# Conditioned experts on one core: a second group leaves PSUM unweighed, GpSimd waits for three tiles, the gates turn one unit later

## The chip, the cores and the metric

One core of a Trainium2 chip runs the kernel. The metric is the time of the device in microseconds for one execution; where several runs are given it is their median. Engines: PE is TensorE, DVE VectorE, ACT ScalarE, POOL GpSimd, SP the queue that issues most transfers. Matmuls read SBUF and write the eight banks of PSUM; GpSimd works on SBUF alone.

## The reference

Two sequences of 512 tokens with 128 features pass through a conditioned layer of experts, and the result is turned by two angles.

```
h = layernorm(x) * ln_g + ln_b                       # over the features
h = (h - mean_t) * rsqrt(var_t + 1e-8)               # over the 512 tokens of a sequence
gamma, beta = subject network(subject_ids)           # small matmuls, softplus
h = h * gamma + beta
probs = softmax(h @ router_w); gates, idx = top_2(probs); gates /= gates.sum(-1)
hid  = relu(h @ exp_w1[e] + exp_b1[e])               # 8 experts, 128 -> 512
eout = hid @ exp_w2[e] + exp_b2[e]                   # 512 -> 128
y = sum_e eout * combine[:, e]                       # two experts of a token have a weight
out = rotate(x + y, theta, phi)                      # pairs of features
```

## The kernel before

**Units and groups.** Everything lies with features on the partitions and 512 tokens in a row. A group is one expert with one sequence, 16 in all; a unit is a quarter (128 columns) of a group's hidden layer, 64 in all. The order of the groups is in `group_parts`: experts 0, 1, 2 with sequence 0, the same with sequence 1, expert 3 with both, then experts 4 to 7 with sequence 0 and again with sequence 1. Each f32 operand is split into a rounded high part and the low rest, so that a product is three matmuls: high x high, low weights x high, high weights x low (`high_passes` and `low_pass` for the first product, `second_product` for the second). A unit is thus three matmuls of 512 columns into one of the `z_ps` banks and three into an `o_ps` bank, in which the four units of a group are summed.

**What each engine does for a unit.** ScalarE writes `hid_hi` (L626) and then the rounded-off activation back into the bank (L628). DVE subtracts the two to `hid_lo` (`split_unit`, L884). The second product of a unit comes three units behind its first (four up to unit 8). DVE takes a finished group out of PSUM with its bias and its gates (`weigh_group`, L909), and GpSimd adds it to `y_sum` (`add_group`, L487). GpSimd also makes most of the split weights: a copy to `w_hi` (L387), a subtraction to `w_lo` (L400). Every engine has its order written out by hand; a wait holds all that stands behind it on that engine.

**The start.** The first four units run pass by pass over four banks (`first_high_passes`). The fifth unit, of expert 1, uses a bank of the second products (`fifth_unit`): two passes with `w_hi` and one with `w_lo` of expert 1, whose first half GpSimd subtracts in `split_low(1, 0)`. Meanwhile DVE normalises the four token tiles of sequence 1 (`normalise(1)`, L715), each of which TensorE transposes (`transpose_tokens`, L997).

**The gates.** Behind unit 11 TensorE computes the router's logits. DVE turns and ranks them between the units 9 to 13 and writes `combine` (L872). TensorE transposes it behind unit `COMBINE_T_AT`, into the bank of group 0, which DVE has evacuated with its bias alone (`evacuate_first`, L890). ScalarE copies it to SBUF (L637), SP stores it in DRAM and loads it again as rows that are the same on all partitions: six loads for the first six groups, then one for each expert from 3 on. Group 0 is then weighed in SBUF (`weigh_first`, L896), and the table `FIRST_WEIGHED` says behind which unit each of the first five groups is weighed.

**The sines.** GpSimd reduces the angles in ten small operations (`sine_arguments`, L421 to L430); ScalarE takes the sines behind unit 28. The waits of the PSUM banks stand at a group's first unit in `second_product`.

Of the kernel before, what the change touches and what calls it, by code (L numbers as in the profile page):

```python
# [6 lines left out]
ALU = mybir.AluOpType  # L7
# [7 lines left out]
P = 128  # L15
B = 2
T = 512
TT = T // P
E = 8
FF = 512  # L20
FC = FF // P
# [15 lines left out]
NO = 4  # L37
# [4 lines left out]
H_READY = (2, 3)  # L42
LOGITS_AT = 11
ROUTE_AT = 9
EVACUATE_AT = 8
STATS_AT = 0
TIME_AT = 1
TIME_RSTD_AT = 2
# [3 lines left out]
H_AT = 5  # L52
PREFILL = 4
EXP_AT = 12
COMBINE_T_AT = 16
MASKS_AT = 14
SINES_AT = 7 * FC
SWAP_AT = UNITS - 12
HALVES = (slice(0, T // 2), slice(T // 2, T))
HIGH_BY_DVE = 3  # L60
FIRST_WEIGHED = {19: 0, 20: 1, 21: 2, 23: 3, 24: 4}
AHEAD_TO = 8
WEIGH_AT = 2

# [22 lines left out]
def group_parts(g):  # L87

    if g < GP:
        return g % FIRST, g // FIRST  # L90
    if g >= GL:
        return E - LAST + (g - GL) % LAST, (g - GL) // LAST
    return FIRST + (g - GP) // B, (g - GP) % B
# [15 lines left out]
def conditioned_experts_kernel(nc, x_tokens, x_features, subject_ids, theta, phi, params, exp_w, out):  # L109
# [3 lines left out]
    with ctx:  # L113
# [3 lines left out]
        def sem(name):  # L117
            return ctx.enter_context(nc.semaphore(name))
# [135 lines left out]
        router_ready = sem("router_ready")  # L254
        logits_ready = sem("logits_ready")
        logits_turned = sem("logits_turned")
        first_evacuated = sem("first_evacuated")
        shifted_ready = sem("shifted_ready")
        e_prob_ready = sem("e_prob_ready")
        rank_ready = sem("rank_ready")  # L260
# [85 lines left out]
        def _(pool):  # L346
# [56 lines left out]
            def split_expert(e):  # L403
                pool.wait_ge(w_loaded[e], 16)
                for half in range(2):
                    copy_high(e, half)
                    split_low(e, half)
# [84 lines left out]
            copy_high(0, 0)  # L492
            split_low(0, 0)
            split_low(0, 1)
            split_low(1, 0)
            pool.wait_ge(xn_by_dve, B * TT)
            copy_high(1, 1)
            split_low(1, 1)
            split_expert(2)
# [13 lines left out]
            split_expert(3)  # L513
            pool.wait_ge(combine_ready, 1)
            split_expert(4)
            add_group(0)
            add_group(1)
            split_expert(5)
            add_group(2)
            add_group(3)  # L520
            sine_arguments()
            add_group(4)
            add_group(5)
            split_expert(6)
# [149 lines left out]
        def _(dve):  # L674
# [209 lines left out]
                nc.vector.tensor_tensor(hid_lo[u % NH][:, :], hid, hid_hi[u % NH][:, :].bitcast(F32),  # L884
                                        ALU.subtract).then_inc(lo_ready, 1)

            def evacuate_first():

                dve.wait_ge(unit_done, FC)
                nc.vector.tensor_scalar(weighted[0][:, :], o_ps[0], b2_cols[:, 0:1], None, ALU.add)\  # L890
                    .then_inc(first_evacuated, 1)

            def weigh_first():
                dve.wait_ge(cb_loaded[0], 16)
                dve.wait_ge(first_evacuated, 1)
                nc.vector.tensor_tensor(weighted[0][:, :], weighted[0][:, :], combine_all[:, 0, 0:T], ALU.mult)\  # L896
                    .then_inc(weighted_ready, 1)

            def weigh_group(g):
# [13 lines left out]
            for u in range(SCALED):  # L913
                split_unit(u)
                if u == STATS_AT:
                    time_stats(1)
                elif u == TIME_AT:
                    halved = half_variance(1)
                    mean_offset(1)
                elif u == ROOT_AT:  # L920
                    rooted = root(1, halved)
                elif u == AFFINE_AT:
                    gamma_column(1)
                    affine(1, rooted)
                elif u == HIGH_AT:
                    dve.wait_ge(affine_ready, 4)
                    affine_of(h_hi[:, 1], xn_t[1], 1, h_hi_ready)
                elif u == H_AT:
                    affine_of(h_all[:, 1], xn_t[1], 1, h_ready)
                if u == EVACUATE_AT:  # L930
                    evacuate_first()
                elif u == ROUTE_AT:
                    turn_logits()
                    shift_logits()
                elif u == ROUTE_AT + 1:
                    first_choice()
                elif u == ROUTE_AT + 2:
                    second_largest()
                elif u == ROUTE_AT + 3:
                    second_choice()  # L940
                elif u == ROUTE_AT + 4:
                    combine_weights()
                elif u == MASKS_AT:
                    feature_masks()
                if FIRST_WEIGHED.get(u) == 0:
                    weigh_first()
                elif u in FIRST_WEIGHED:
                    weigh_group(FIRST_WEIGHED[u])
                elif u % FC == WEIGH_AT and u // FC > 5:
                    weigh_group(u // FC - 1)  # L950
                elif u == SWAP_AT:
                    dve.wait_ge(y_added, FIRST_DONE)
                    nc.vector.stream_shuffle(swapped[:, :], y_sum[:, 0, :], [p ^ 1 for p in range(32)])\
                        .then_inc(swap_ready, 1)
                    dve.wait_ge(factors_ready, 1)
                    nc.vector.tensor_scalar(turned[:, :], y_sum[:, 0, :], feat[:, 8, 0:1], None, ALU.mult)\
                        .then_inc(turn_ready, 1)
                elif u == SWAP_AT + 1:
                    dve.wait_ge(swap_ready, 1)
                    dve.wait_ge(turn_ready, 1)  # L960
                    nc.vector.scalar_tensor_tensor(out_sb[:, 0, :], swapped[:, :], feat[:, 7, 0:1], turned[:, :],
                                                   ALU.mult, ALU.add).then_inc(first_out_ready, 1)
# [29 lines left out]
        def _(pe):  # L992
            def mm(o, l, r, start=True, stop=True):
                return nc.tensor.matmul(o, l, r, start=start, stop=stop)  # L994
# [81 lines left out]
            def fifth_unit():  # L1076

                e, cols = group_parts(PREFILL // FC)[0], slice(0, P)
                z = z_of(PREFILL)
                pe.wait_ge(h_ready, H_READY[0])  # L1080
                pe.wait_ge(w_hi_by_act, 2)
                mm(z, w_hi[e][:, cols], h_hi[:, 0], True, False)
                mm(z, w_hi[e][:, cols], h_lo[:, 0], False, False)
                pe.wait_ge(w_lo_ready, 2 * e + 1)
                mm(z, w_lo[e][:, cols], h_hi[:, 0], False, True).then_inc(z_ready, 1)

            def second_product(u):

                g, c = u // FC, u % FC
                e, b = group_parts(g)  # L1090
                if c == 0:
                    if g < FIRST or g >= GP and b == 0:
                        pe.wait_ge(w_lo_ready, 2 * e + 2)
                    if g > NO:
                        pe.wait_ge(weighted_ready, g - NO + 1)
                    elif g == NO:
                        pe.wait_ge(first_evacuated, 1)
                        pe.wait_ge(combine_t_ready, 1)
                    elif g == 0:
                        pe.wait_ge(h_ready, H_READY[0])  # L1100
                    elif g == 1:
                        pe.wait_ge(lo_ready, PREFILL + 1)
                    elif g == 2:
                        pe.wait_ge(h_ready, H_READY[1])
                    elif g == 3:
                        pe.wait_ge(logits_turned, 1)
                o = o_ps[g % NO]
                cols = slice(FF + c * P, FF + (c + 1) * P)
                hi, lo = w_hi[e][:, cols], w_lo[e][:, cols]
                if high_on_dve(u):  # L1110
                    pe.wait_ge(hi_by_dve, highs_by_dve(u))
                else:
                    pe.wait_ge(hi_by_act, highs_by_act(u))
                mm(o, hi, hid_hi[u % NH][:, :], c == 0, False)
                mm(o, lo, hid_hi[u % NH][:, :], False, False)
                pe.wait_ge(lo_ready, u + 1)
                mm(o, hi, hid_lo[u % NH][:, :], False, c == FC - 1).then_inc(unit_done, 1)
# [31 lines left out]

            def combine_transpose():  # L1150
                pe.wait_ge(combine_ready, 1)
                pe.wait_ge(first_evacuated, 1)
                transposed(combine_ps[0:E * B * TT, 0:P], combine[:, :, :].rearrange("p e j -> p (e j)"))\
                    .then_inc(combine_t_ps, 1)

# [3 lines left out]
            fifth_unit()  # L1159
            transpose_tokens(1, range(TT))  # L1160
            second_product(0)
            for u in range(PREFILL + 1, UNITS):
                high_passes(u)
                low_pass(u)
                if u == LOGITS_AT:
                    logits()
                if u <= AHEAD_TO:
                    second_product(u - LEAD - 1)
                if u >= AHEAD_TO:
                    if u - LEAD < SCALED:  # L1170
                        second_product(u - LEAD)
                    else:
                        last_product(u - LEAD)
                if u == COMBINE_T_AT:
                    combine_transpose()
# [48 lines left out]
```

## Time and profile before

| what | value |
|---|---|
| runs | 109.04, 105.98, 110.4 us (median 109.04) |
| the profiled execution | 106.14 us, span 104.3 us |
| granted TensorE clock | 0.998 |
| PE, DVE, ACT, POOL busy | 96%, 78%, 78%, 71% |
| the chain that ended last | PE 85%, DVE 9%, issue 2%, ACT 1% |
| HBM | 9.80 MB read, 99 GB/s over the span |

The span runs from the first to the last instruction of the profiled execution; its time is 1.84 us longer. All times in rows are microseconds from the span's start, unless marked ns. The ends of matmuls are modelled, so the step from one start to the next tells more than a duration: 128x512 matmuls in a stream start about 0.23 us apart, each row gives 0.39 for its length.

### The profile page before, as it was taken

Reading aid. Unit: us, or ns where it says so; the run is one execution under the profiler, and the core shown is the slowest. Engines: PE = TensorE matmul, PEld = TensorE weight load, DVE = VectorE, ACT = ScalarE, POOL = GpSimd, SP = SyncE. Lnnn points to the kernel's source line nnn. Section 1 sums busy time; section 2 is a strip of 40 time slices with the busy share of each in tenths; the row PEclk is TensorE's granted clock in tenths of the full one; section 3 lists DMA queues with packets and bytes.
Section 4 is the critical chain, followed back from the end, with each engine's and each line's share of the span. In section 5 each row is a group of like instructions: output and inputs, shape, how many; then the busy total and the mean of one; then the engine's idle time right before and its main releaser. Section 6 shows DMA issues by size and latency. Waiting matters only on the chain.

```text
span 104.3 us, 1602 instructions
## 1 busy us (share of the span) xinstructions
PE 100.2 (96%) x456; PEld 78.9 (76%) x456; DVE 80.9 (78%) x181; ACT 81.3 (78%) x146; POOL 73.8 (71%) x111
## 2 busy tenths in 40 slices
PE   6999899999999999999999999999999999999990
PEld 2354767888887788888888888888888888888980
DVE  1689999998699958987918894959687759979950
ACT  4137899999799889999799969796969699983231
POOL 6879369949600863999789999798998999804310
PEclk9999999999999999999999999999999999999999
DMA  2898999100000038999400000000000000200003
GB/s 76 224 350 241 415 419 366 60 6 0 3 0 0 13 100 257 273 406 423 157 3 0 0 0 3 0 0 0 6 0 0 0 0 0 101 3 0 0 0 101
DMA packets 4232, 10.44 MB, mean 100 GB/s; under 512 B 576, under 2 KB 1408, under 8 KB 4224
## 3 DMA queue, kind: packets, MB, share of 16 engines
q1 hardware_dynamic: 3968, 10.22, 27.6%
q10 hardware_dynamic: 192, 0.13, 0.4%
q0 software_dynamic: 64, 0.00, 0.4%
q8 instruction: 3, 0.05, 0.2%
q14 instruction: 5, 0.04, 0.1%
HBM read 9.80 MB, written 0.56 MB: 99 GB/s over the span
## 4 chain that ended last, share of the span: by engine, by line
PE 85%; DVE 9%; issue 2%; ACT 1%; DVEq 0%
PE z_ps L994 44%; PE o_all L994 41%; DVE hid_lo L884 2%; PE o_all L997 1%; DVE red L828 1%; DVE t_stats L723 1%; DVE mask L831 1%; DVE logits_sb L838 1%; ACT h_hi L573 1%; DVE pick L831 0%; DVE logits_t L836 0%; ACT out_sb L666 0%; ACT out_sb L668 0%; DVE combine L872 0%; DVE t_s L739 0%
## 5 line engine op out<-in xcount | busy, mean ns | idle before, releaser
L884 DVE TENSOR_TENSOR hid_lo<-z_ps,hid_hi 128x512 fp32r<-128x512 f32 x59 | 40.2, 688 | 12.8 <-ACT z_ps L628 12.1
L626 ACT ACTIVATE hid_hi<-z_ps,packed 128x512 fp32r<-128x512 f32 x52 | 36.4, 700 | 8.8 <-PE z_ps L994 5.5
L628 ACT ACTIVATE z_ps<-z_ps,packed 128x512 f32<-128x512 f32 x59 | 39.2, 667 | 0.7
L994 PE MATMUL z_ps<-h_hi,w_hi 128*128 128x512 f32 x63 | 24.2, 392 | 0.4 <-ACT h_hi L573 0.4
L994 PE MATMUL z_ps<-h_hi,w_lo 128*128 128x512 f32 x63 | 24.1, 389 | 0.0
L994 PE MATMUL z_ps<-h_lo,w_hi 128*128 128x512 f32 x63 | 24.1, 389 | 0.0
L994 PE MATMUL o_all<-hid_lo,w_hi 128*128 128x512 f32 x60 | 23.5, 392 | 0.0
L994 PE MATMUL o_all<-hid_hi,w_hi 128*128 128x512 f32 x60 | 23.4, 391 | 0.0
L994 PE MATMUL o_all<-hid_hi,w_lo 128*128 128x512 f32 x60 | 23.3, 389 | 0.0
L400 POOL TENSOR_TENSOR w_lo<-w_raw,w_hi 128x512 fp32r<-128x512 f32 x16 | 20.7, 1291 | 3.0 <-ACT w_hi L606 1.8
L487 POOL TENSOR_TENSOR y_sum<-y_sum,weighted 128x512 f32<-128x512 f32 x14 | 18.1, 1294 | 5.9 <-DVE weighted L896 2.6
L387 POOL CAST w_hi<-w_raw 128x512 fp32r<-128x512 f32 x14 | 8.6, 612 | 8.0 <-DVE combine L872 6.6
L994 PEld LDWEIGHTS z_ps<-h_hi,w_hi 128*128 128x128 f32 x63 | 11.8, 188 | 3.2 <-issue 0.9
L994 PEld LDWEIGHTS z_ps<-h_hi,w_lo 128*128 128x128 f32 x63 | 11.8, 188 | 2.5
L994 PEld LDWEIGHTS z_ps<-h_lo,w_hi 128*128 128x128 f32 x63 | 11.8, 188 | 2.5
L994 PEld LDWEIGHTS o_all<-hid_lo,w_hi 128*128 128x128 f32 x60 | 11.3, 188 | 2.8 <-DVE hid_lo L884 0.5
L994 PEld LDWEIGHTS o_all<-hid_hi,w_lo 128*128 128x128 f32 x60 | 11.3, 188 | 2.3
L994 PEld LDWEIGHTS o_all<-hid_hi,w_hi 128*128 128x128 f32 x60 | 11.3, 188 | 2.3
L909 DVE SCALAR_TENSOR_TENSOR weighted<-o_all,packed,combine_all 128x512 f32<-128x512 f32 x14 | 10.4, 743 | 0.0
L994 PE MATMUL z_ps<-zeros 128*128 128x512 bf16 (+2 forms) x25 | 7.4, 436 | 1.0 <-DVE zeros L801 1.0
L661 ACT ACTIVATE hid_hi<-z_ps 128x512 fp32r<-128x512 f32 x4 | 2.4, 598 | 3.8 <-DVE z_ps L968 3.8
L994 PEld LDWEIGHTS z_ps<-zeros 128*128 128x128 bf16 x25 | 2.3, 112 | 3.5 <-issue 1.7
(167 smaller groups left out, 100.8 us busy)
## 6 DMA issues: line engine op xcount, KB each, us to landing
w_raw<-exp_w_dram SPq DMA_DIRECT2D x8, 512.0 KB, 10.2
combine_all<-combine_dram SPq DMA_DIRECT2D x5, 512.0 KB, 8.7
combine_all<-combine_dram SPq DMA_DIRECT2D x6, 256.0 KB, 4.9
y_sum<-x_features_dram SPq DMA_DIRECT2D x1, 512.0 KB, 9.3
x_tok<-x_tokens_dram SPq DMA_DIRECT2D x2, 128.0 KB, 2.3
x_tok<-x_tokens_dram SPq DMA_DIRECT2D x1, 256.0 KB, 5.2
out_dram<-out_sb SPq DMA_DIRECT2D x1, 256.0 KB, 2.0
packed<-params_dram SPq DMA_DIRECT2D x1, 248.0 KB, 4.3
```

The source lines that it names most:

```text
L387: nc.gpsimd.tensor_copy(w_hi[e][:, cols], w_raw[:, e, cols]).then_inc(w_hi_by_pool, 1)
L400: nc.gpsimd.tensor_tensor(w_lo[e][:, cols], w_raw[:, e, cols], w_hi[e][:, cols].bitcast(F32), ALU.subtract).then_inc(w_lo_ready, 1)
L487: nc.gpsimd.tensor_tensor(y_sum[:, b, :], y_sum[:, b, :], weighted[g % NT][:, :], ALU.add)\
L573: nc.scalar.activation(out_half, xn_t[0][:, half, :], ACT.Identity, scale=t_s[:, 0, SCALE:SCALE + 1], bias=t_s[:, 0, BIAS:BIAS + 1]).then_ ...
L626: nc.scalar.activation(hid_hi[u % NH][:, :], z_of(u), ACT.Relu, bias=bias)\
L628: nc.scalar.activation(z_of(u), z_of(u), ACT.Relu, bias=bias)\
L661: nc.scalar.activation(hid_hi[u % NH][:, :], z_of(u), ACT.Relu).then_inc(hi_by_act, 1)
L723: n = step(nc.vector.bn_stats(t_stats[:, b, half, :], xn_t[b][:, half, :]))
L828: settle(nc.vector.tensor_reduce(red[:, m, :], src[:, :, :], axis=AX_X, op=op))
L884: nc.vector.tensor_tensor(hid_lo[u % NH][:, :], hid, hid_hi[u % NH][:, :].bitcast(F32), ALU.subtract).then_inc(lo_ready, 1)
L909: nc.vector.scalar_tensor_tensor(weighted[g % NT][:, :], o_ps[g % NO], b2_cols[:, e:e + 1], combine_all[:, e, b * T:(b + 1) * T], ALU.add, ...
L994: return nc.tensor.matmul(o, l, r, start=start, stop=stop)
```

## The change

Nothing of what is computed changes. Six edits of order:
- `split_low(1, 0)` on GpSimd waits until seven of the eight token tiles are normalised. The wait for all eight, which stood behind it, goes.
- The `w_lo` pass of the fifth unit leaves `fifth_unit` and comes behind the transposes and `second_product(0)`.
- The transpose of the gates comes behind unit 17 instead of 16, and with it ScalarE's copy.
- Group 1 too is evacuated with its bias alone, behind unit 15, and weighed in SBUF later; `second_product(20)` waits for that evacuation and no longer for a weighing.
- The first five groups are weighed behind the units 20, 21, 23, 24, 25 instead of 19, 20, 21, 23, 24.
- The sines' arguments come ahead of the first `add_group` instead of behind the fourth.

```diff
-EVACUATE_AT = 8
+EVACUATE_AT = (8, 15)
-COMBINE_T_AT = 16
+COMBINE_T_AT = 17
-FIRST_WEIGHED = {19: 0, 20: 1, 21: 2, 23: 3, 24: 4}
+FIRST_WEIGHED = {20: 0, 21: 1, 23: 2, 24: 3, 25: 4}
...
             split_low(0, 1)
+            pool.wait_ge(xn_by_dve, B * TT - 1)
             split_low(1, 0)
-            pool.wait_ge(xn_by_dve, B * TT)
             copy_high(1, 1)
...
             split_expert(4)
+            sine_arguments()
             add_group(0)
             add_group(1)
             split_expert(5)
             add_group(2)
             add_group(3)
-            sine_arguments()
...
+            def evacuate(g):
+
+                dve.wait_ge(unit_done, (g + 1) * FC)
+                nc.vector.tensor_scalar(weighted[g][:, :], o_ps[g], b2_cols[:, g:g + 1], None, ALU.add)\
+                    .then_inc(evacuated, 1)
+
+            def weigh_evacuated(g):
+                dve.wait_ge(cb_loaded[g], 16)
+                dve.wait_ge(evacuated, g + 1)
+                nc.vector.tensor_tensor(weighted[g][:, :], weighted[g][:, :], combine_all[:, g, 0:T], ALU.mult)\
+                    .then_inc(weighted_ready, 1)
...
+            def fifth_unit_low_weights():
+                e = group_parts(PREFILL // FC)[0]
                 pe.wait_ge(w_lo_ready, 2 * e + 1)
-                mm(z, w_lo[e][:, cols], h_hi[:, 0], False, True).then_inc(z_ready, 1)
+                mm(z_of(PREFILL), w_lo[e][:, 0:P], h_hi[:, 0], False, True).then_inc(z_ready, 1)
...
-                    if g > NO:
+                    if g == NO + 1:
+                        pe.wait_ge(evacuated, 2)
+                    elif g > NO:
                         pe.wait_ge(weighted_ready, g - NO + 1)
...
             transpose_tokens(1, range(TT))
             second_product(0)
+            fifth_unit_low_weights()
```

TensorE's order at the fifth unit (`o_all` holds all four `o_ps` banks; the pass with `w_lo1` is the fifth unit's low-weight pass, the rows with `hid_hi0` and `hid_lo0` are `second_product(0)`):

```order
 L994 MATMUL o_all<-h_hi,w_hi1 128x512
 L994 MATMUL o_all<-h_lo,w_hi1 128x512
-L994 MATMUL o_all<-h_hi,w_lo1 128x512
 L997 MATMUL o_all<-ident,xn_tok 128x128 x4
 L994 MATMUL o_all<-hid_hi0,w_hi0 128x512
 L994 MATMUL o_all<-hid_hi0,w_lo0 128x512
 L994 MATMUL o_all<-hid_lo0,w_hi0 128x512
+L994 MATMUL o_all<-h_hi,w_lo1 128x512
 L994 MATMUL z_ps0<-h_hi,w_hi1 128x512
```

The pass moves past four transposes and three matmuls, and stands directly ahead of unit 5.

DVE's order from the split of unit 15 on (L884 is `split_unit`, L890 an evacuation, L896 a weighing in SBUF, L909 one out of PSUM):

```order
 L884 TENSOR_TENSOR hid_lo3<-z_ps2,hid_hi3 128x512
+L890 TENSOR_SCALAR weighted1<-o_all,packed 128x512
 L884 TENSOR_TENSOR hid_lo0<-z_ps3,hid_hi0 128x512
 L884 TENSOR_TENSOR hid_lo1<-z_ps0,hid_hi1 128x512
 L884 TENSOR_TENSOR hid_lo2<-z_ps1,hid_hi2 128x512
 L884 TENSOR_TENSOR hid_lo3<-z_ps2,hid_hi3 128x512
+L884 TENSOR_TENSOR hid_lo0<-z_ps3,hid_hi0 128x512
 L896 TENSOR_TENSOR weighted0<-weighted0,combine_all 128x512
-L884 TENSOR_TENSOR hid_lo0<-z_ps3,hid_hi0 128x512
-L909 SCALAR_TENSOR_TENSOR weighted1<-o_all,packed,combine_all 128x512
 L884 TENSOR_TENSOR hid_lo1<-z_ps0,hid_hi1 128x512
+L896 TENSOR_TENSOR weighted1<-weighted1,combine_all 128x512
```

An evacuation is new behind unit 15; the weighing of group 0 moves past the split of unit 20, and that of group 1 past the split of unit 21 and becomes one of two SBUF tiles.

## Rows read from the trace of the kernel before

**Rows 1.** The page, part 1: busy us (share of the span) xinstructions of each engine
```profile
PE 100.2 (96%) x456; PEld 78.9 (76%) x456; DVE 80.9 (78%) x181; ACT 81.3 (78%) x146; POOL 73.8 (71%) x111
```

**Rows 2.** The chain of waits in order of time: start us, us, what
```profile
33.98 0.28 DVE combine L872
...
35.99 0.68 PE z_ps L994 x3
```

**Rows 3.** TensorE's timeline, 13.7 to 17.4 (start us, us, instruction, idle before)
```profile
13.78 0.39 PE L994 MATMUL o_all<-h_lo,w_hi 128*128 128x512 f32 x1
14.12 0.50 PE L994 MATMUL o_all<-h_hi,w_lo 128*128 128x512 f32 x1
14.46 0.84 PE L997 MATMUL o_all<-ident,xn_tok 128*128 128x128 f32 x4
...
15.61 0.46 PE L994 MATMUL o_all<-hid_lo,w_hi 128*128 128x512 f32 x1
15.91 0.40 PE L994 MATMUL z_ps<-h_hi,w_hi 128*128 128x512 f32 x1
...
17.05 0.49 PE L994 MATMUL o_all<-hid_lo,w_hi 128*128 128x512 f32 x1
17.38 0.40 PE L994 MATMUL z_ps<-h_hi,w_hi 128*128 128x512 f32 x1
```

**Rows 4.** DVE's instructions on tile `xn_tok`, 12 to 16: duration ns min/median/max
```profile
L715 DVE TENSOR_SCALAR xn_tok<-x_tok,mean_var,tok_s x4: 333/334/1229, 12.9 to 14.6; 128x128 f32<-128x128 f32 x4
```

**Rows 5.** GpSimd's timeline, 12.7 to 17
```profile
12.77 1.29 POOL L400 TENSOR_TENSOR w_lo<-w_raw,w_hi 128x512 fp32r<-128x512 f32 x1 [1.82 <-ACT w_hi L606]
14.98 0.61 POOL L387 CAST w_hi<-w_raw 128x512 fp32r<-128x512 f32 x1 [0.92 <-DVE xn_tok L715]
15.67 1.30 POOL L400 TENSOR_TENSOR w_lo<-w_raw,w_hi 128x512 fp32r<-128x512 f32 x1
```

**Rows 6.** DVE's timeline, 12.9 to 21.8
```profile
12.92 2.00 DVE L715 TENSOR_SCALAR xn_tok<-x_tok,mean_var,tok_s 128x128 f32<-128x128 f32 x4
14.84 0.68 DVE L884 TENSOR_TENSOR hid_lo<-z_ps,hid_hi 128x512 fp32r<-128x512 f32 x1
...
21.07 0.68 DVE L884 TENSOR_TENSOR hid_lo<-z_ps,hid_hi 128x512 fp32r<-128x512 f32 x1
```

**Rows 7.** ScalarE's timeline, at unit 0 and at its first wait for TensorE
```profile
13.66 0.65 ACT L628 ACTIVATE z_ps<-z_ps,packed 128x512 f32<-128x512 f32 x1
...
28.14 0.69 ACT L626 ACTIVATE hid_hi<-z_ps,packed 128x512 fp32r<-128x512 f32 x1 [0.59 <-PE z_ps L994]
```

**Rows 8.** TensorE's timeline, at unit 5's second product and at the gates
```profile
21.97 0.40 PE L994 MATMUL o_all<-hid_lo,w_hi 128*128 128x512 f32 x1
...
33.83 0.39 PE L994 MATMUL o_all<-hid_lo,w_hi 128*128 128x512 f32 x1
...
34.68 0.39 PE L994 MATMUL z_ps<-h_hi,w_lo 128*128 128x512 f32 x1
```

**Rows 9.** DVE's timeline: an evacuation, units 15 to 17, weighing of group 0
```profile
24.71 0.74 DVE L890 TENSOR_SCALAR weighted<-o_all,packed 128x512 f32<-128x512 f32 x1
...
35.23 2.06 DVE L884 TENSOR_TENSOR hid_lo<-z_ps,hid_hi 128x512 fp32r<-128x512 f32 x3
...
40.08 0.69 DVE L896 TENSOR_TENSOR weighted<-weighted,combine_all 128x512 f32<-128x512 f32 x1
```

**Rows 10.** ScalarE's timeline: the copy of the gates, the first sine
```profile
34.73 0.26 ACT L637 COPY combine_t<-o_all 64x128 f32<-64x128 f32 x1
...
52.97 0.20 ACT L642 ACTIVATE ang<-ang 128x4 f32<-128x4 f32 x1
```

**Rows 11.** GpSimd's timeline: groups 0 and 1 added, sines' arguments first and last
```profile
40.85 2.73 POOL L487 TENSOR_TENSOR y_sum<-y_sum,weighted 128x512 f32<-128x512 f32 x2 [2.62 <-DVE weighted L896]
...
50.04 0.20 POOL L421 TENSOR_SCALAR ang<-angles 128x4 f32<-128x4 f32 x1
...
52.74 0.20 POOL L430 TENSOR_SCALAR ang<-ang 128x4 f32<-128x4 f32 x1
```

More of the change, by code:

```diff
@@ L256, in conditioned_experts_kernel @@
         logits_turned = sem("logits_turned")
-        first_evacuated = sem("first_evacuated")
+        evacuated = sem("evacuated")
         shifted_ready = sem("shifted_ready")
@@ L885, in split_unit @@
                                         ALU.subtract).then_inc(lo_ready, 1)
[L887 to L896, printed above, removed]
+            def evacuate(g):
[6 more added lines that the diff above has]
+                nc.vector.tensor_tensor(weighted[g][:, :], weighted[g][:, :], combine_all[:, g, 0:T], ALU.mult)\
                     .then_inc(weighted_ready, 1)
@@ L929, in _ @@
                     affine_of(h_all[:, 1], xn_t[1], 1, h_ready)
-                if u == EVACUATE_AT:
-                    evacuate_first()
+                if u in EVACUATE_AT:
+                    evacuate(EVACUATE_AT.index(u))
                 elif u == ROUTE_AT:
@@ L944, in _ @@
                     feature_masks()
-                if FIRST_WEIGHED.get(u) == 0:
-                    weigh_first()
+                if FIRST_WEIGHED.get(u) in (0, 1):
+                    weigh_evacuated(FIRST_WEIGHED[u])
                 elif u in FIRST_WEIGHED:
@@ L1093, in second_product @@
                         pe.wait_ge(w_lo_ready, 2 * e + 2)
-                    if g > NO:
+                    if g == NO + 1:
+                        pe.wait_ge(evacuated, 2)
+                    elif g > NO:
                         pe.wait_ge(weighted_ready, g - NO + 1)
                     elif g == NO:
-                        pe.wait_ge(first_evacuated, 1)
+                        pe.wait_ge(evacuated, 1)
                         pe.wait_ge(combine_t_ready, 1)
@@ L1151, in combine_transpose @@
                 pe.wait_ge(combine_ready, 1)
-                pe.wait_ge(first_evacuated, 1)
+                pe.wait_ge(evacuated, 1)
                 transposed(combine_ps[0:E * B * TT, 0:P], combine[:, :, :].rearrange("p e j -> p (e j)"))\
```

## The prediction

> **What bounds the kernel now.** I read the busy shares first [rows 1]: TensorE is busy 96% of the span, every other engine 71 to 78%. So only TensorE's gaps can be won. The chain of waits says where they are [rows 2]: from 35.99 us on it is matmuls alone, three per 0.68 us (0.227 each), up to the last products; the combine weights (DVE, 33.98) stand in front of them. I therefore read TensorE's starts and looked for steps over 0.23 us. Between 13.7 and 36 us there are four places.
> - The fifth unit's low-weight pass starts 0.34 after the pass ahead of it (13.78, 14.12), and the transposes start 0.34 after that [rows 3]. It waited for GpSimd's subtraction, 12.77 to 14.06 [rows 5].
> - The transposes then go at the pace at which DVE normalises the tokens. Four tiles take 2.00 us [rows 6], although three of them take 0.333 and one 1.229 [rows 4]: the long one starts at 12.92, under that GpSimd subtraction, and ends with it.
> - `second_product(0)` waits for `hid_lo` of unit 0 (DVE, from 14.84 [rows 6]): its low pass is at 15.61 and the next matmul 0.30 later. The same happens at 17.05 to 17.38 (0.33) with unit 1 [rows 3].
> - The transpose of the gates stands between the matmul at 33.83 and unit 17, whose second matmul is at 34.68 [rows 8].
>
> **The sum is made against the profiled execution:** span 104.3, time 106.14, so 1.84 lie around the span. It is near the fastest of the runs shown (105.98, 109.04, 110.4); their median is 2.9 above it. The scatter of these three is larger than anything below.
>
> **Part 1: GpSimd holds still for three tiles, the low-weight pass comes behind `second_product(0)`.**
> - DVE: the tiles start at 12.92 with nothing of GpSimd beside them. Behind the long one, which ends at 14.15, the three short ones end 0.26 apart, at 14.92 the last. Without a long one the ends are 13.25, 13.51, 13.77 and 14.03: the last tile 0.9 earlier.
> - Unit 0's `hid_lo` can't use all of that: ScalarE writes its input from 13.66 to 14.31 [rows 7]. DVE starts it at 14.31 instead of 14.84, 0.53 earlier.
> - TensorE: behind 13.78 the transposes follow at 14.01 with no low weights to wait for and all tiles there in time; 4 x 0.11 to 14.45. The two high passes follow, and the low one waits for `hid_lo`: 15.61 - 0.53 = 15.08.
> - Then the low-weight pass. When GpSimd's subtraction starts is shown by no row. By the wait it can start at 13.84 (0.06 behind its releaser, as at 14.98 behind 14.92 [rows 5, 6]) and end at 15.13. But DVE's fourth tile then runs (13.69 to 14.03), and [rows 4] show that such a tile and such a subtraction don't run side by side. If GpSimd is the one that waits, it runs from 14.03 to 15.32, and the pass starts at 15.38. I take this end: in the only case that the rows hold, the one that came second waited (GpSimd from 12.77, the tile from 12.92), and here the second is GpSimd. As before, the matmul behind a pass that was held by its weights comes 0.34 later: unit 5 at 15.72 instead of 15.91, 0.19 won. With the other end nothing holds the pass, and it and unit 5 follow at 15.38 and 15.61 or sooner: 0.30 and the 0.10 of the next point, 0.40 in all.
> - At unit 1's `hid_lo` (0.53 earlier as well) the step of 0.33 becomes 0.23: 0.10 more with the first end. **Part 1: 0.29 (0 to 0.40).**
>
> The Trainium skill, page "SBUF — State Buffer", section "Who interferes with whom", says that the pair of ports shared by VectorE and GpSimd goes to whichever issues first, for its whole instruction, and the other is blocked; [rows 4] agree, 1.229 against 0.333. By that rule part 1 is 0.29, without it 0.40.
>
> What follows must keep the 0.29. ScalarE works without a gap until 28.14, where it first waits for TensorE [rows 7], so DVE's lead melts from 0.53 to about 0.2 by unit 5. The tightest pair is there: `hid_lo` 5 is ready at 21.75 (21.07 + 0.68 [rows 6]) and used at 21.97 [rows 8], 0.22 of room. After: ready about 21.53, used 21.68; it just holds. GpSimd's queue moves by 0.35 (its next copy 15.32 instead of 14.98); that is made up in its wait for batch 1's `h`, and no weight is needed that soon. Cost nothing.
>
> **Part 2: the gates' transpose one unit later.** Undisturbed, unit 17 would start at 33.83 + 0.23 = 34.06 and its second matmul at 34.29; it is at 34.68, so 0.39 are lost now. One unit (1.36) later the gates have been ready for over 1 us, also when everything is 0.3 earlier, because DVE's routing starts from TensorE's logits. What stays is a transpose in a running stream, 0.06 to 0.11 by the step of the four transposes. **Part 2: 0.30 (0.25 to 0.35).**
>
> **What is later for it, and its cover.** The need is counted from 34.68 [rows 8]: unit u from 17 on starts at 34.45 + 1.36 (u - 17), the second product of unit u - 3 comes 0.68 behind, its low pass 1.13 behind; all of it 0.59 earlier after the change.
> - ScalarE's copy of the gates goes behind unit 17: from 34.73-34.99 [rows 10] to about 35.8-36.07, 1.07 later; so is the store and every broadcast load. `second_product(16)`, which needs the copy, comes at about 37.3: 1.2 of cover.
> - The first broadcast was there by 40.08 [rows 9], so by 41.15 now. DVE asks for it behind unit 20 at about 40.7: it waits up to 0.4, with unit 21 queued behind; unit 21's `hid_lo` is used at about 44.5 and would be ready at 42.4. Covered by 2.
> - Group 1 is evacuated too: 0.74 [rows 9] behind unit 15, where DVE is behind already (three units in a row from 35.23 [rows 9]). Unit 16 is ready at 36.8 instead of 36.5, used at about 37.7. Covered. It frees `o_all`'s second bank, so `second_product(20)` no longer waits for a weighing; group 6's bank needs the weighing behind DVE's unit 23, which TensorE wants in the row of its unit 26, and the bank one unit (1.36) later; a weighing takes 0.74.
> - That makes the weighing of group 1 a product of two SBUF tiles, like the 0.69 at 40.08, which ran while GpSimd was idle (until 40.85 [rows 11]). Now GpSimd adds group 0 (1.3 each, 2.73 for two [rows 11]) just then, and by [rows 4] DVE may wait up to 1.3 for it. Unit 22's `hid_lo` is then ready at 44.5, used at 45.9: 1.4 of cover left.
> - The sines' arguments: ten small operations, 50.04 to 52.94 [rows 11], move into GpSimd's wait before group 0. ScalarE's sine starts at 52.97 now [rows 10], just behind them; 0.6 earlier it would have waited 0.5 for them, which TensorE's cover would have hidden as well. Worth 0, and GpSimd is some 2 us further on at its sixth split.
>
> **Sum:** 0.29 + 0.30 = 0.59. Nothing behind 36 us changes its step. 106.14 - 0.6 = **105.5 us**, span 103.7.
>
> **The rivals.**
> - *Both in full* (0.40 + 0.35): GpSimd gets in before the fourth tile's end, 105.4. For: the wait asks for three tiles only. Against: [rows 4].
> - *The early gain is given back.* ScalarE is full until 28 us and the room at unit 5 is 0.15 by my own count; if TensorE waits there again, only part 2 remains: 106.14 - 0.30 = 105.8.
> - *The gates' gain isn't there*, because the transpose inside the stream costs as much as now, or the late copy holds `second_product(16)`: 106.14 - 0.29 = 105.85.
> - *Slower: the low weights come too late.* They were ahead of the transposes and had 0.11 of delay; now TensorE stands behind them in order. The place is the weight load behind `second_product(0)`; both gains are used up if the subtraction ends later than about 15.95, that is, starts later than 14.65. If DVE's work on unit 0 (14.31, 0.68) held GpSimd as the tile does, it would end at 15.0 + 1.3 = 16.3: unit 5 at 16.65, 0.74 lost, 0.10 and 0.30 regained: 106.5. Against: GpSimd's subtraction at 15.67 takes the same 1.30 [rows 5] beside DVE's unit 1 (that one reads PSUM and one SBUF tile).
> - *Slower: the broadcasts.* If the first lands not at 41.1 but after about 43.9, DVE's queue holds TensorE, microsecond for microsecond. From 106.2 up to 108.
>
> **Numbers.** Forecast 0.50; both in full 0.15; early gain back 0.13; no gain at the gates 0.09; low weights late 0.09; broadcasts late 0.04. By mechanism the time lies between 105.3 and 106.5. The runs shown scatter from 0.2 below to 4.3 above the profiled one, and the same cut taken from their median gives 108.4, so the range is 104.9 to 108.9. About 2% is what a measurement of this kernel can tell from no change; every case but the last lies inside it (0.6% forecast). Chances: within 2% 0.83; faster 0.12, which is scatter alone, since no case gives 2.1 us; slower 0.05, from the broadcasts and scatter.
>
> **What would show it.** DVE's four tiles take about 1.1 us in all, none over 0.45; GpSimd's subtraction starts near 14.03; unit 5's first pass is at 15.7 and unit 6's at 17.1; no step over 0.35 near 33.5 to 36; the copy of the gates near 35.8; the second two-SBUF weighing longer than 0.69 without a gap on TensorE. I am wrong if unit 5 starts after 15.91, if TensorE shows a new gap at units 5 to 9 or 20 to 24, or if its step behind 36 us is no longer 0.68 per three.

## The result and the profile after

| | before | changed |
|---|---|---|
| median of 14 runs, us | 106.26 | 105.73 |
| span of the profiled execution, us | 104.3 | 103.9 |
| ratio, with its 95% interval | | 0.9948 [0.9932, 0.9964] |

The change gains 0.55 us of 106.26 by the ratio (0.4 to 0.7). The forecast was 0.6 from the profiled execution, 105.5 us, within 2%. Some executions of the same program, those profiled of e2, e5, e7 and e8 among them, begin their products near 13.6 us instead of 10.5 to 10.9 and end some 3 to 4 us later; the ratios leave them out, all but that of e8, which has no others.

TensorE is as busy as it was [rows 1]. All rows below have the columns of the rows above; the page's part 1 of the changed kernel:

```profile
PE 99.8 (96%) x456; PEld 79.1 (76%) x456; DVE 81.3 (78%) x182; ACT 81.3 (78%) x146; POOL 74.0 (71%) x111
```

The start, answering to [rows 3]. TensorE's timeline of the changed kernel:

```profile
13.84 0.39 PE L994 MATMUL o_all<-h_lo,w_hi 128*128 128x512 f32 x1
14.07 0.60 PE L997 MATMUL o_all<-ident,xn_tok 128*128 128x128 f32 x4
...
15.14 0.50 PE L994 MATMUL o_all<-hid_lo,w_hi 128*128 128x512 f32 x1
15.47 0.39 PE L994 MATMUL o_all<-h_hi,w_lo 128*128 128x512 f32 x1
15.70 0.40 PE L994 MATMUL z_ps<-h_hi,w_hi 128*128 128x512 f32 x1
...
16.86 0.39 PE L994 MATMUL o_all<-hid_lo,w_hi 128*128 128x512 f32 x1
17.08 0.39 PE L994 MATMUL z_ps<-h_hi,w_hi 128*128 128x512 f32 x1
```

The two traces differ by 0.07 us before any edit acts: unit 0's first matmul is at 10.71 before and 10.78 here. Where I compare traces I therefore count from that matmul. The transposes follow the fifth unit's second pass in step; unit 5 comes 4.92 behind the first matmul instead of 5.20, unit 6 6.30 instead of 6.67. The next three views say why: the tiles (answering to [rows 4]), GpSimd [rows 5] and DVE [rows 6] of the changed kernel.

```profile
L715 DVE TENSOR_SCALAR xn_tok<-x_tok,mean_var,tok_s x4: 340/342/345, 13.0 to 13.8; 128x128 f32<-128x128 f32 x4
```

```profile
13.92 1.32 POOL L400 TENSOR_TENSOR w_lo<-w_raw,w_hi 128x512 fp32r<-128x512 f32 x1 [2.90 <-DVE xn_tok L715]
15.19 0.61 POOL L387 CAST w_hi<-w_raw 128x512 fp32r<-128x512 f32 x1
```

```profile
12.98 1.12 DVE L715 TENSOR_SCALAR xn_tok<-x_tok,mean_var,tok_s 128x128 f32<-128x128 f32 x4
14.39 0.69 DVE L884 TENSOR_TENSOR hid_lo<-z_ps,hid_hi 128x512 fp32r<-128x512 f32 x1 [0.29 <-ACT z_ps L628]
```

No tile is long any more, and DVE now waits 0.29 us for ScalarE's half of unit 0. Further on there is one new step, at unit 5's low half (TensorE's matmuls, then its weight loads), where the kernel before had none (its matmul at 21.97 [rows 8] and the next one):

```profile
22.20 0.39 PE L994 MATMUL z_ps<-h_hi,w_hi 128*128 128x512 f32 x1
```

The changed kernel:

```profile
21.65 0.50 PE L994 MATMUL o_all<-hid_lo,w_hi 128*128 128x512 f32 x1
21.99 0.40 PE L994 MATMUL z_ps<-h_hi,w_hi 128*128 128x512 f32 x1
```

```profile
21.65 0.19 PEld L994 LDWEIGHTS o_all<-hid_lo,w_hi 128*128 128x128 f32 x1 [0.28 <-DVE hid_lo L884]
```

0.34 instead of 0.23: 0.11 lost. At unit 12 the lead over the kernel before is 0.25 (16.30 instead of 16.55, counted from the first matmul).

The gates, answering to [rows 8] as well: the transpose stands in the stream, and only the second matmul behind it shows its price, 0.57 us behind the 35.01 pass instead of the 0.46 of two steps. In the kernel before it was 0.85 (33.83 to 34.68).

```profile
35.01 0.39 PE L994 MATMUL o_all<-hid_lo,w_hi 128*128 128x512 f32 x1
35.24 0.27 PE L997 MATMUL o_all<-ident,combine 128*64 128x128 f32 x1
35.26 0.48 PE L994 MATMUL z_ps<-h_hi,w_hi 128*128 128x512 f32 x1
35.58 0.39 PE L994 MATMUL z_ps<-h_hi,w_lo 128*128 128x512 f32 x1
```

What moved, in the changed kernel: the copy of the gates comes later and ScalarE's first sine 0.56 earlier [rows 10]; DVE's two weighings from SBUF [rows 9] and GpSimd's first adds [rows 11] come later.

```profile
35.91 0.26 ACT L637 COPY combine_t<-o_all 64x128 f32<-64x128 f32 x1
...
52.41 0.20 ACT L642 ACTIVATE ang<-ang 128x4 f32<-128x4 f32 x1
```

```profile
41.13 0.69 DVE L896 TENSOR_TENSOR weighted<-weighted,combine_all 128x512 f32<-128x512 f32 x1 [0.19 <-DMA combine_all<-combine_dram]
...
42.34 1.42 DVE L896 TENSOR_TENSOR weighted<-weighted,combine_all 128x512 f32<-128x512 f32 x1
```

```profile
41.91 1.30 POOL L487 TENSOR_TENSOR y_sum<-y_sum,weighted 128x512 f32<-128x512 f32 x1 [0.81 <-DVE weighted L896]
43.83 1.29 POOL L487 TENSOR_TENSOR y_sum<-y_sum,weighted 128x512 f32<-128x512 f32 x1 [0.63 <-DVE weighted L896]
```

DVE waited 0.19 for the broadcast, and its second product of two SBUF tiles took 1.42 beside GpSimd's add, 0.69 alone. TensorE shows no step there.

### The profile page after: what moved, and what is told of

The parts are those of the page before. It is cut to its first block, busy times and chain, and to the rows that moved or that the text cites. A ratio compares the mean times of both kernels' runs of the same rounds, so it can differ in the third digit from the quotient of the medians.

```text
span 103.9 us, 1604 instructions
## 1 busy us (share of the span) xinstructions
PE 99.8 (96%) x456; PEld 79.1 (76%) x456; DVE 81.3 (78%) x182; ACT 81.3 (78%) x146; POOL 74.0 (71%) x111
## 4 chain that ended last, share of the span: by engine, by line
PE 93%; DVE 3%; ACT 1%; issue 1%; DVEq 0%
PE z_ps L994 47%; PE o_all L994 45%; PE o_all L997 1%; DVE t_stats L723 1%; ACT h_hi L573 1%; ACT out_sb L666 0%; ACT out_sb L668 0%; DVE t_s L773 0%; DVE t_s L739 0%; DVE t_mv L725 0%; DVE t_s L749 0%; DVE t_s L731 0%; DVE t_s L741 0%; DVE t_s L747 0%; DVE t_s L766 0%
## 5 line engine op out<-in xcount | busy, mean ns | idle before, releaser
L884 DVE TENSOR_TENSOR hid_lo<-z_ps,hid_hi 128x512 fp32r<-128x512 f32 x59 | 40.2, 688 | 12.6 <-ACT z_ps L628 11.9
L909 DVE SCALAR_TENSOR_TENSOR weighted<-o_all,packed,combine_all 128x512 f32<-128x512 f32 x13 | 9.7, 742 | 0.0
```

Of the source, the lines that this page charges most:

```text
L909: nc.vector.scalar_tensor_tensor(weighted[g % NT][:, :], o_ps[g % NO], b2_cols[:, e:e + 1], combine_all[:, e, b * T:(b + 1) * T], ALU.add, ...
```

## The experiments

The table has, for all kernels but e2, e5, e7 and e8, the starts counted from unit 0's first matmul, in us, from one trace each. "Rotation" is the first matmul with `rot`, the last place where all work on one track.

| kernel | unit 5 | unit 6 | unit 12 | rotation | ratio to before, 95% |
|---|---|---|---|---|---|
| before | 5.20 | 6.67 | 16.55 | 88.52 | |
| changed | 4.92 | 6.30 | 16.30 | 87.99 | 0.9948 [0.9932, 0.9964] |
| e1, early part alone | 4.94 | 6.33 | 16.32 | 88.33 | 0.9982 [0.9957, 1.0006] |
| e2b, gates alone | 5.21 | 6.68 | 16.60 | 88.35 | 0.9979 [0.9958, 1.0000] |
| e3, no stillness | 5.43 | 6.79 | 16.59 | 88.27 | 0.9993 [0.9971, 1.0015] |
| e4, pass in its old place | 5.98 | 7.36 | 17.16 | 88.82 | 1.0023 [1.0000, 1.0046] |
| e5b, all four tiles | 5.07 | 6.46 | 16.31 | 87.98 | 0.9959 [0.9935, 0.9982] |
| e6, two tiles | 5.50 | 6.89 | 16.69 | 88.40 | 0.9978 [0.9953, 1.0002] |
| e8b, sines late | 4.94 | 6.30 | 16.31 | 89.71 | 1.0107 [1.0067, 1.0147] |
| e9, gamma early | 4.96 | 6.32 | 16.25 | 87.93 | 0.9925 [0.9898, 0.9952] |

**The two parts apart.** e1 is the kernel before with the first two edits:

```diff
+            pool.wait_ge(xn_by_dve, B * TT - 1)
             split_low(1, 0)
-            pool.wait_ge(xn_by_dve, B * TT)
...
             second_product(0)
+            fifth_unit_low_weights()
```

> The kernel before with the early part alone: GpSimd waits for three tiles, the fifth unit's low-weight pass stands behind second_product(0). My theory: TensorE's lead over the kernel before is 0.37 us at unit 6 and 0.26 from unit 6's second group of products on (0.11 is lost at hid_lo of unit 5), and the stall at the gates stays 0.39 as before, since DVE's routing moves with TensorE. Time 0.26 below the kernel before, ratio about 0.9975. Rival (the whole gain comes from the gates and the early lead is swallowed by DVE's queue): the last products start where they did, ratio 1.000. Rival (the early lead also helps the gates, because DVE gets ahead): the gates' stall shrinks below 0.3 and the ratio is 0.996 or less.

Measured: leads of 0.34 at unit 6 and 0.23 at unit 12, but 0.19 at the rotation. The gates' loss grew a little; TensorE's timeline of e1:

```profile
33.42 0.39 PE L994 MATMUL o_all<-hid_lo,w_hi 128*128 128x512 f32 x1
33.94 0.30 PE L997 MATMUL o_all<-ident,combine 128*64 128x128 f32 x1
...
34.31 0.39 PE L994 MATMUL z_ps<-h_hi,w_lo 128*128 128x512 f32 x1
```

From the pass ahead of the transpose to the second matmul behind it 0.89 us go by, 0.85 in the kernel before: DVE's routing did not follow the whole lead (`combine` starts 0.19 earlier, from the first matmul, TensorE's unit 16 0.23). My size was 0.26, neither rival held. e2 and e2b are the changed kernel with these two edits undone:

```diff
-            pool.wait_ge(xn_by_dve, B * TT - 1)
             split_low(1, 0)
+            pool.wait_ge(xn_by_dve, B * TT)
...
             fifth_unit()
+            fifth_unit_low_weights()
             transpose_tokens(1, range(TT))
             second_product(0)
-            fifth_unit_low_weights()
```

> The changed kernel with the early part undone (GpSimd's wait and the low-weight pass as before), so gates one unit later, two groups evacuated, sines' arguments early. My theory: TensorE's starts up to unit 16 as in the kernel before, no stall at the gates but 0.11 for the transpose in the stream, 0.30 us gained, ratio about 0.997. Rival (the whole gain is the early part's): ratio 1.000, with a new gap at units 18 to 24.

Ratio 0.9944 [0.9908, 0.9981]. The places come from a second run of the same kernel:

> The kernel of e2_gates_only again, for an undisturbed profile. From the first matmul of unit 0 to the rotation of y_sum the kernel before takes 88.52 us, the changed one 87.99, the early part alone 88.33. My theory: the two parts add, so 88.52 - (0.53 - 0.19) = 88.18 here, with no step at the gates but the 0.1 behind the transpose. Rival (the two parts overlap, each alone gives more): below 88.1.

0.17 at the rotation, no step at the gates but the transpose's own 0.12. Alone the parts give 0.19 and 0.17, together 0.53. Of the missing 0.17, 0.04 is the gates' loss that grew in e1, and 0.09 lies ahead of unit 16 in e2b (22.08 against 21.99 from the first matmul), where its order is still that of the kernel before; so much do two traces of one order differ. From unit 16 to the rotation e2b gains 0.26, the changed kernel 0.28. The remaining 0.04 is below what traces of one order differ by. The ratios can't size the parts: both intervals reach 1, and the same kernel gave 0.9944 and 0.9979. Nor do e1 and e2b separate the edits of the gates' part from each other; that it is the transpose's place is read from the steps alone.

**The early part's two edits need each other.** e3 lets GpSimd go early, the pass stays late:

```diff
-            pool.wait_ge(xn_by_dve, B * TT - 1)
             split_low(1, 0)
+            pool.wait_ge(xn_by_dve, B * TT)
```

> The changed kernel, but GpSimd subtracts expert 1's first half as early as before (no wait for tiles). The low-weight pass keeps its new place. My theory: a tile of DVE takes 1.2 us again, hid_lo of unit 0 starts near 14.84, the transposes go at the tiles' pace, and the pass, which filled a gap before, now adds 0.23 behind second_product(0): unit 5 starts near 16.1, later than the 15.9 of the kernel before, unit 6 near 17.5. Lead of the last products over the kernel before 0.3 - 0.13 = 0.2, so 0.35 slower than the changed kernel. Rival (the place of the pass is what brings the early gain): unit 5 near 15.7, time as the changed kernel's.

The tiles of e3 (columns as in [rows 4]) are the old ones:

```profile
L715 DVE TENSOR_SCALAR xn_tok<-x_tok,mean_var,tok_s x4: 334/335/1221, 13.1 to 14.7; 128x128 f32<-128x128 f32 x4
```

Unit 5 is at 5.43, later than before (5.20), as expected: the pass no longer fills a gap. At the rotation e3 is 0.28 behind the changed kernel (expected 0.35). e4 keeps the stillness and puts the pass back:

```diff
             fifth_unit()
+            fifth_unit_low_weights()
             transpose_tokens(1, range(TT))
             second_product(0)
-            fifth_unit_low_weights()
```

> The changed kernel with the low-weight pass back ahead of the transposes; GpSimd still waits for three tiles. My theory: TensorE stands before the weights from 14.07 to 15.3 with everything behind it, unit 5 starts near 16.7 instead of 15.70; 1.0 us slower than the changed kernel at unit 5, a tenth less later on where waits on DVE vanish, ratio to the kernel before about 1.004. Rival (DVE's stillness alone brings the gain, the pass's place costs nothing): time as the changed kernel's, 0.995.

TensorE stood before the weights (e4's timeline), unit 5 is at 5.98, and 0.83 us of the 1.06 are left at the rotation:

```profile
15.05 0.51 PE L994 MATMUL o_all<-h_hi,w_lo 128*128 128x512 f32 x1 [1.05 <-POOL w_lo L400]
```

Either edit alone is worse by 0.3 to 0.8 us than both.

**How many tiles GpSimd must wait for.** e6 has `B * TT - 2` in the new wait, e5 and e5b have `B * TT`:

> The changed kernel, GpSimd waits for two tiles of sequence 1 only. Its subtraction then starts near 13.65, ahead of the fourth tile's start at 13.77. Theory (who comes first holds the other up): the fourth tile, or already the third's successor, ends near 14.7-14.9 instead of 14.10; the last transpose waits for it (near 14.9), hid_lo of unit 0 starts near 14.8, unit 5 near 15.9; 0.2 to 0.4 slower than the changed kernel, with the low weights there in time (14.95). Rival (they share, the 1.229 of before had another cause): tiles stay at 0.34, unit 5 at 15.6 or earlier, 0.1 faster than the changed kernel.

The fourth tile came second and was held. Unit 5 comes 0.58 later than in the changed kernel (expected 0.2), the rotation 0.41. Tiles and GpSimd of e6:

```profile
L715 DVE TENSOR_SCALAR xn_tok<-x_tok,mean_var,tok_s x4: 339/343/1302, 13.1 to 13.9; 128x128 f32<-128x128 f32 x4
```

```profile
13.81 1.31 POOL L400 TENSOR_TENSOR w_lo<-w_raw,w_hi 128x512 fp32r<-128x512 f32 x1 [2.64 <-DVE xn_tok L715]
```

> The changed kernel, GpSimd waits for all four tiles of sequence 1 instead of three. Question: what the overlap of GpSimd's subtraction with the fourth tile is worth, and whether the two block each other for the whole instruction. In the changed kernel the subtraction starts at 13.92 beside a tile that ends at 14.10 and takes 1.32. Theory A (its first 0.2 us or so don't need what the tile holds): here it starts near 14.18, takes 1.29 and ends near 15.47; the low-weight pass starts near 15.5-15.6 instead of 15.47, unit 5 at 15.85 instead of 15.70, 0.1 us slower. Theory B (it was blocked until the tile's end): it starts at 14.18, but takes 1.14 or so, or ends at 15.24 as before, nothing lost.

e5 has the changed kernel's ratio (0.9947 [0.9922, 0.9971]). The places come from a second run:

> The kernel of e5_all_tiles again (GpSimd waits for the fourth tile too), for an undisturbed profile. Theory A (GpSimd's subtraction runs beside the last 0.2 us of a tile at nearly no cost): it starts 0.25 later than in the changed kernel, takes 1.27 to 1.30, and the low-weight pass and unit 5 come 0.0 to 0.15 later. Theory B (it was blocked until the tile's end): it ends at the same distance from the tile as in the changed kernel (1.14 behind it).

GpSimd and TensorE in e5b, where the last tile runs from 13.53 to 13.87:

```profile
13.95 1.28 POOL L400 TENSOR_TENSOR w_lo<-w_raw,w_hi 128x512 fp32r<-128x512 f32 x1 [3.15 <-DVE xn_tok L715]
```

```profile
15.29 0.50 PE L994 MATMUL o_all<-h_hi,w_lo 128*128 128x512 f32 x1
15.62 0.39 PE L994 MATMUL z_ps<-h_hi,w_hi 128*128 128x512 f32 x1
```

Theory A holds: in the changed kernel the subtraction starts 0.18 ahead of its tile's end (14.10) and takes 1.32, here it starts 0.08 behind and takes 1.28. The overlap brings the weights 0.22 earlier for 0.04 of its length. Unit 5 is 0.15 later without it. And yet unit 12 and the rotation are where they were (16.31, 87.98): the changed kernel loses 0.11 at unit 5's low half, where e5b has no step (21.55 to 21.78). So a lead above what that place lets through is worth nothing.

**The step at unit 5's low half.** e7 puts `h_hi` and `h_all` of sequence 1 one unit later (`HIGH_AT = 5`, `H_AT = 6`):

> The changed kernel with sequence 1's h_hi and h_all on DVE each one unit later (behind the splits of units 5 and 6 instead of 4 and 5). The low half of unit 5 is then ready near 21.35 instead of 21.60. My theory (0.11 us are lost at 21.65 to 21.99, because the weight load of that pass waits for hid_lo): the step becomes 0.23 and the time is 0.11 below the changed kernel, ratio to the kernel before 0.994, if the logits (which need h_lo of sequence 1 from GpSimd, now ready near 24.8) don't start later than 25.3. Rival (that step has another cause, or the next pair of waits gives it back): unit 12 starts at 27.08 or later, no gain.

The rival's outcome came, no gain: 0.9993 [0.9969, 1.0018]. The step is gone and unit 12 is 0.05 earlier than in the changed kernel, but a wait behind it takes more back: unit 14 comes 1.52 behind unit 13 and unit 15 1.63 behind unit 14, instead of 1.36 each. DVE and GpSimd ahead of them:

```profile
30.60 1.09 DVE L842 TENSOR_TENSOR shifted<-logits_sb,red 128x64 f32<-128x64 f32 x1
```

```profile
30.31 1.30 POOL L400 TENSOR_TENSOR w_lo<-w_raw,w_hi 128x512 fp32r<-128x512 f32 x1
```

`shifted` takes 0.23 in the changed kernel. GpSimd's queue was later by the late `h_all`, and its last subtraction of expert 3 met the routing. That this one collision makes both late units is argued from the order, not tested. e9 moves less:

```diff
                 elif u == ROOT_AT:
                     rooted = root(1, halved)
+                    gamma_column(1)
                 elif u == AFFINE_AT:
-                    gamma_column(1)
                     affine(1, rooted)
```

> The changed kernel with sequence 1's gamma column (0.12 us on DVE) one unit earlier, in the 0.19 us in which DVE waits for ScalarE ahead of unit 3. The splits of units 4 and 5 then come 0.12 earlier, and hid_lo of unit 5 is ready at 21.48 instead of 21.60. My theory (the step of 0.34 at 21.65 to 21.99 is the weight load's wait for that hid_lo): the step is 0.23 to 0.25, unit 12 starts 0.1 earlier, and the time is 0.1 below the changed kernel, ratio to the kernel before 0.994. Rival (a wait behind it takes the lead back, as where h_hi was put off): unit 12 or 17 starts where it did, no gain.

The step is half gone: 0.28 instead of 0.34, where I expected 0.23 to 0.25. TensorE's matmuls of e9, then the weight load:

```profile
21.72 0.44 PE L994 MATMUL o_all<-hid_lo,w_hi 128*128 128x512 f32 x1
22.00 0.39 PE L994 MATMUL z_ps<-h_hi,w_hi 128*128 128x512 f32 x1
```

```profile
21.66 0.19 PEld L994 LDWEIGHTS o_all<-hid_lo,w_hi 128*128 128x128 f32 x1 [0.22 <-DVE hid_lo L884]
```

Unit 12 is 0.05 and the rotation 0.06 earlier than in the changed kernel, half of what I expected. Counted from the first matmul, DVE's split of unit 3 starts 0.03 later than in the changed kernel and unit 5's only 0.03 earlier (10.11 instead of 10.14), since ScalarE now sets the splits of the units 3 and 4. The median is 105.61 us, the lowest here, but the intervals of the two ratios overlap, and 0.06 is less than two traces of one order differed by (0.09 in e2b). That e9 beats the changed kernel is not shown.

Set side by side, the traces size the step. All start times are us from each span's start:

| kernel | weight load | its matmul | load ahead by | next matmul | step |
|---|---|---|---|---|---|
| before | 21.80 | 21.97 | 0.17 | 22.20 | 0.23 |
| e5b | 21.43 | 21.55 | 0.12 | 21.78 | 0.23 |
| e2b | 21.66 | 21.77 | 0.11 | 22.00 | 0.23 |
| e9 | 21.66 | 21.72 | 0.06 | 22.00 | 0.28 |
| e1 | 21.42 | 21.43 | 0.01 | 21.76 | 0.33 |
| changed | 21.65 | 21.65 | 0.00 | 21.99 | 0.34 |

With the load 0.11 or more ahead the stream loses nothing. With less, the next matmul starts 0.34 behind the load, so the loss is what is missing to 0.11.

**The sines' arguments.** e8 and e8b are the changed kernel with them in the old place:

```diff
             split_expert(4)
-            sine_arguments()
             add_group(0)
...
             add_group(3)
+            sine_arguments()
```

> The changed kernel with the sines' arguments back behind add_group(3). My theory: ScalarE waits about 0.5 us for them at its sine (52.9 instead of 52.4), no gap on TensorE, same last products as the changed kernel. Rival (the arguments are on the path once TensorE is 0.5 earlier): a gap on TensorE near unit 31 or 32, time 0.1 to 0.5 above the changed kernel.

e8's ratio, 1.0437, is no measure of the edit, but its trace had gaps on TensorE near 60 us. So again:

> The kernel of e8_sines_late again, since both of its executions began their products late. In that one ScalarE stood 2.07 us before its sine, and TensorE lost 1.5 us at units 30 to 33. My new theory: without the sines' early arguments GpSimd comes to them only behind the adds of groups 0 to 3 and expert 5's split, and group 1's add is itself later than in the kernel before (weighed a unit later and in SBUF); ScalarE's lead over TensorE covers some 0.6 us of that wait, the rest is TensorE's: a step of TensorE over 0.5 near 56 us, and 1.4 to 1.7 us more than the changed kernel, ratio to the kernel before about 1.009. Rival (my old one: the wait is 0.5 us and hidden): no step on TensorE, ratio 0.995.

1.72 us more than the changed kernel at the rotation, and a ratio 1.07% above the kernel before: my theory held (1.4 to 1.7 expected), the rival did not. e8b's ScalarE, GpSimd and TensorE:

```profile
51.04 1.28 ACT L642 ACT_TABLE_LOAD   x1
54.44 0.20 ACT L642 ACTIVATE ang<-ang 128x4 f32<-128x4 f32 x1 [2.11 <-POOL ang L430]
```

```profile
43.77 1.30 POOL L487 TENSOR_TENSOR y_sum<-y_sum,weighted 128x512 f32<-128x512 f32 x1 [0.63 <-DVE weighted L896]
...
54.21 0.20 POOL L430 TENSOR_SCALAR ang<-ang 128x4 f32<-128x4 f32 x1
```

```profile
55.37 0.50 PE L994 MATMUL o_all<-hid_hi,w_hi 128*128 128x512 f32 x1 [0.18 <-ACT hid_hi L626]
...
56.64 0.50 PE L994 MATMUL o_all<-hid_lo,w_hi 128*128 128x512 f32 x1 [0.54 <-DVE hid_lo L884]
```

## Why the prediction was right, and where it was not

- *Only TensorE's gaps count, and the four places.* Held. Behind the gates the step is 0.68 per three in both traces.
- *DVE's tiles.* 1.12 us in all, forecast 1.11; unit 0's `hid_lo` 3.61 behind the first matmul, forecast 3.60.
- *The low-weight pass.* Forecast 15.38, measured 15.47 - 0.07 = 15.40. But the reason was not mine. I let the subtraction wait until the fourth tile's end and hold the pass; it began 0.18 us ahead of that end, and what set the pass was only the step behind `second_product(0)`'s low half, 0.33. That is the other end of my own list, which I had rejected ("nothing holds the pass", unit 5 at 15.61 or sooner): unit 5 came at 15.70 - 0.07 = 15.63 and won 0.28, not 0.19. That both ends gave 15.38 for the pass is why its time fitted. The Trainium skill, page "SBUF — State Buffer", section "Who interferes with whom", has the second comer blocked for the first one's whole instruction. e6 agrees in kind (tile 1.302 instead of 0.343). The size differs here in both orders: 0.18 us of overlap cost GpSimd 0.04, and e6's tile ended at 15.21, 0.09 behind GpSimd's recorded end at 15.12, although it takes 0.34 alone. The measurement decides.
- *What follows must keep it.* This step failed. I gave unit 5's `hid_lo` 0.22 us of room, from its end to its matmul, and wrote that 0.15 would be left. The weight load stands between, since the wait for `hid_lo` holds it too. In the kernel before it started 0.05 behind `hid_lo`'s end:

```profile
21.80 0.19 PEld L994 LDWEIGHTS o_all<-hid_lo,w_hi 128*128 128x128 f32 x1
```

  and 0.17 ahead of its matmul, of which 0.11 are needed (the table above). So the room was 0.06, not 0.22. DVE led by 0.22 us there (its split starts at 10.36 before, 10.14 after, from the first matmul), and TensorE could lead by no more than 0.22 + 0.06 = 0.28. Measured, the next matmul leads by 0.28 (11.49 before, 11.21 after), and 0.11 of the lead in front of it went back. The prediction had called a new gap at the units 5 to 9 a sign of being wrong; here it was. That the end was near the forecast (lead 0.25 for 0.29) is luck: two misses cancel, 0.08 too little at unit 6 and 0.11 too much behind it. The rival "given back" was right on the place and wrong on the size.
- *Part 2, 0.30 (0.25 to 0.35).* Held: in the changed kernel's own steps the loss falls from 0.39 to 0.11, so 0.28. At the rotation the changed kernel against e1 gives 0.34, e2b against the kernel before 0.17, or 0.26 from unit 16 on. The transpose in the stream costs 0.11, the upper end of what I took.
- *What is later, and its cover.* The copy came at 35.91, the weighing of group 1 took 1.42, the broadcast cost 0.19, and all of it was hidden as worked out.
- *The sines' arguments, "worth 0".* Wrong. I priced leaving them where they were as a wait of 0.5 us that cover would hide. That is the kernel before shifted by 0.6. But this change itself puts GpSimd's add of group 1 1.5 us later (its end from 43.58 before to 45.07 in e8b), and behind it come expert 5, two adds and the arguments: the wait is 2.1 us. ScalarE's lead, already shortened by the 1.28 us of the table load, covers the smaller part of it, and TensorE loses 1.7. The edit that I priced at nothing is what keeps the other edits from a loss. The sum didn't suffer, because the edit is in the change.
- *The slow rivals.* Neither came. The subtraction ended at 15.24 - 0.07 = 15.17, 0.8 us ahead of the 15.95 from which on it would have used up both gains; the broadcasts waited 0.19 of the 2 covered.

## What to carry to other kernels

Where one engine runs a stream without gaps, a gain upstream is worth no more than what its feeders gain at the tightest hand-over, plus the room there. Find that place before pricing the gain, and measure the room at the weight load, not at the matmul. Price each edit of a change with the other edits in place: an edit that I priced at nothing from the old kernel's rows (the sines) was worth 1.7 us here. Two edits that make and fill one gap (GpSimd still, the pass moved) have to be tried together.

## What the runs showed of the hardware

- A DVE operation of 128x64 with two SBUF inputs, 0.23 us alone, took 1.09 beside a GpSimd subtraction (e7); one of 128x512, 0.69 alone, took 1.42 beside a GpSimd add.
- The recorded times of DVE and GpSimd overlap a little even where one holds the other. A subtraction of GpSimd that began 0.18 us ahead of a tile's end took 0.04 more (1.32 instead of 1.28). The other way round DVE ended 0.09 behind GpSimd instead of the 0.34 that its tile takes alone (e6), and the weighing of group 1 ended 0.55 behind it (43.76, 43.21) instead of 0.69. Which of the two engines' recorded times holds the free part is not shown.
- The wait for `hid_lo`, the moving operand, held the weight load of that matmul too. With the load 0.11 to 0.17 us ahead of its matmul nothing was lost; 0.06 ahead cost 0.05, and 0.00 or 0.01 ahead 0.10 to 0.11. The next matmul came 0.34 behind the late load in each kernel.
